# Gated linear attention between two int8 feed-forwards: the gate product and the roots' give-back in bf16 with stacked parts

### What is the reference?

```
x = x + 0.5 * ffn(layernorm(x), rhs)      # int8-rounded rows and columns, 1024 x 1024
x = x + attn(layernorm(x), ...)
x = x + 0.5 * ffn(layernorm(x), rhs)

attn(u):
  q, k, v = u @ Wq, u @ Wk, u @ Wv        # 16 heads, 32 keys, 64 values each
  gk = log_sigmoid(u @ Wgk1 @ Wgk2 + bgk2) / 16     # Wgk1: 1024 x 16, Wgk2: 16 x 512
  h  = h * exp(gk) + k v^T ;  o = (q * 32**-0.5) h  # scan over time
  g  = u @ Wg
  o  = o * rsqrt(mean(o * o over a head) + 1e-5) * gnw * g * sigmoid(g)
  return o @ Wo
```

### What does the change do?

The front rounds keep the float32 gate product, with the float32 weights now in a borrowed piece of WG. In the main rounds a float32 matmul with SUM adds the 8 partial sums and leaves them in 8 groups of 16 rows; ScalarE rounds the result to bf16 (`act_zh`), and VectorE turns every second group of 16 into the low part (`dve_zlow`; PICK holds -1 on those rows and 0 elsewhere). WG2 holds high parts in some rows and low parts in others, so that a single bf16 product of 64 stacked rows sums high and low products. The roots go the same way: ScalarE writes them to ZB in bf16, VectorE replaces two rows of each group of 32 by low parts (`dve_rsl`), and BACK adds high and low. The give-backs stand a few matmuls later in the products around them. `dve_rsl` of tile 1 stands between the statistics of the next round's two tiles. GNP's, Wgk1's and the other small loads stay; Wgk2 is loaded later, one chunk of Wv waits for the first split of Wv, and the split of Wg waits for the last float32 gate product at its piece 12.

```diff
-    WG2 = sb("WG2", KD)
+    WG2 = sb("WG2", KD, BF16)
-    BACK = sb("BACK", 128)
+    BACK = sb("BACK", 128, BF16)
+    SUM = sb("SUM", 128)
+    PICK = sb("PICK", 3)
+    ZB = sb("ZB", 256, BF16)
+    WG2F = WG[:, 14 * D:15 * D].bitcast(F32)
+    def pe_zsum(e, r):
+        e.wait_ge(*at("a_z", r))
+        ins = e.matmul(bank(5)[:, 256:512], SUM[:, :], ZS[:, :], start=True, stop=True)
+        done(ins, "t_zs", r)
     def pe_gk(e, r):
-        e.wait_ge(*at("a_z", r))
+        if not is_main(r):
...
+            return
+        e.wait_ge(*at("v_zl", r))
+        e.wait_ge(*at("v_w2"))
         if r > NP:
             e.wait_ge(*at("v_h", r - 1, 1))
-        for mc in range(4):
-            ins = e.matmul(bank(4 + mc // 2)[:, (mc % 2) * 256:(mc % 2 + 1) * 256],
-                           WG2[:, mc * 128:(mc + 1) * 128], ZS[:, :], start=True, stop=True)
+        for m in range(2):
+            for b in range(2):
+                rows, mc = slice(b * 64, (b + 1) * 64), 2 * b + m
+                ins = e.matmul(bank(4 + b)[:, m * 256:(m + 1) * 256], WG2[rows, mc * 128:(mc + 1) * 128],
+                               ZB[rows, :], start=True, stop=True, tile_position=(b * 64, 0))
         done(ins, "t_gk", r)
     def pe_rb(e, r, il):
-        e.wait_ge(*at("a_rs", r, il))
+        e.wait_ge(*at("v_rsl", r, il))
...
-            ins = e.matmul(bank(4 + g)[:, 0:256], BACK[rows, :], ZS[rows, :],
+            ins = e.matmul(bank(4 + g)[:, 0:256], BACK[rows, :], ZB[rows, :],
                            start=True, stop=True, tile_position=(g * 32, 0))
-            pe_v(e, r, 0, 1, between=((8, lambda: pe_rb(e, r - 1, 1)),) if r > NP else ())
+            pe_v(e, r, 0, 1, between=((14, lambda: pe_rb(e, r - 1, 1)),) if r > NP else ())
             pe_z(e, r)
-            pe_v(e, r, 1, 0, between=(...) if r == NP else ())
+            sums = ((6, lambda: pe_zsum(e, r)),)
+            pe_v(e, r, 1, 0, between=sums + (...))
             pe_gk(e, r)
-            pe_g(e, r, 3, between=((24, lambda: pe_ms(e, r, 0)), (40, lambda: pe_rb(e, r, 0))))
+            pe_g(e, r, 3, between=((24, lambda: pe_ms(e, r, 0)), (44, lambda: pe_rb(e, r, 0))))
-        pe_wo(e, 0, between=((24, lambda: pe_ms(e, NR - 1, 1)), (34, lambda: pe_rb(e, NR - 1, 1))))
+        pe_wo(e, 0, between=((24, lambda: pe_ms(e, NR - 1, 1)), (38, lambda: pe_rb(e, NR - 1, 1))))
     def dve_stats(e, n):
         for il in range(2):
+            if il == 1 and n - 1 > NP:
+                dve_rsl(e, n - 2, 1)
+    def dve_zlow(e, r):
+        e.wait_ge(*at("a_zh", r))
+        done(e.scalar_tensor_tensor(ZB[:, :], ZB[:, :], PICK[:, 1:2], bank(5)[:, 256:512], ALU.mult, ALU.add),
+             "v_zl", r)
+    def dve_rsl(e, r, il):
+        e.wait_ge(*at("a_rs", r, il))
+        done(e.scalar_tensor_tensor(ZB[:, :], ZB[:, :], PICK[:, 2:3], ZS[:, :], ALU.mult, ALU.add), "v_rsl", r, il)
     # vector_body, main rounds
             if r > NP:
                 dve_ofl(e, r - 1, 1)
+            dve_zlow(e, r)
             dve_min(e, r)
...
             dve_am(e, r, 1)
+            dve_rsl(e, r, 0)
             dve_or(e, r, 0)
+    def act_zh(e, r):
+        e.wait_ge(*at("t_zs", r))
+        done(e.copy(ZB[:, :], bank(5)[:, 256:512]), "a_zh", r)
     def act_rs(e, r, il):
-        done(e.activation(ZS[:, :], ZS[:, :], AF.Exp, scale=-0.5), "a_rs", r, il)
+        e.activation(ZS[:, :], ZS[:, :], AF.Exp, scale=-0.5)
+        e.drain()
+        done(e.copy(ZB[:, :], ZS[:, :]), "a_rs", r, il)
     # scalar_body, main rounds
                 act_ofh(e, r - 1, 1)
+            act_zh(e, r)
             act_v(e, r, 1, 0)
```

More of the change, by code:

```diff
@@ L118, in build_program @@
     WQS = [(AM, GS)[c // 4][:, (c % 4) * KD:(c % 4 + 1) * KD] for c in range(8)]
-    WVS = [WG[:, c * 2 * D:(c + 1) * 2 * D].bitcast(F32) for c in range(8)]
+    WVS = [WG[:, c % 7 * 2 * D:(c % 7 + 1) * 2 * D].bitcast(F32) for c in range(8)]
+    WG2F = WG[:, 14 * D:15 * D].bitcast(F32)
     STG = [QT[:, 0:512], QT[:, 512:1024], KHN[:, :]]
@@ L172, in build_program @@
     signal("t_f1", [(0, il, h) for h in range(2) for il in range(2)] + halves(fronts[2:]))
+    for nm in ("t_zs", "a_zh", "v_zl"):
+        signal(nm, mains)
     for nm in ("t_z", "t_gk", "a_z", "a_abs", "a_l", "a_ep", "v_m", "v_bc", "a_istd"):
@@ L185, in build_program @@
         signal(nm, halves(main))
-    for nm in ("t_ms", "a_rs", "t_rb"):
+    for nm in ("t_ms", "a_rs", "v_rsl", "t_rb"):
         signal(nm, main)
@@ L193, in build_program @@
         signal(nm, tiles)
-    for nm in ("g_const", "v_const", "v_w1", "v_aa", "t_abc", "a_abc", "v_yh"):
+    for nm in ("g_const", "v_const", "v_w1", "v_w2", "v_aa", "t_abc", "a_abc", "v_yh"):
         signal(nm, [()])
@@ L217, in build_program @@
     d_uth, d_utl = [sem("d_uth0"), sem("d_uth1")], [sem("d_utl0"), sem("d_utl1")]
-    d_small, d_o = sem("d_small"), sem("d_o")
+    d_small, d_o, d_w2 = sem("d_small"), sem("d_o"), sem("d_w2")
     d_wo = [sem(f"d_wo{i}") for i in range(4)]
@@ L475, in pe_z @@
         done(ins, "t_z", r)
+    def pe_zsum(e, r):
+        e.wait_ge(*at("a_z", r))
+        ins = e.matmul(bank(5)[:, 256:512], SUM[:, :], ZS[:, :], start=True, stop=True)
+        done(ins, "t_zs", r)
     def pe_gk(e, r):
-        e.wait_ge(*at("a_z", r))
+        if not is_main(r):
+            e.wait_ge(*at("a_z", r))
+            e.wait_ge(d_w2, 16 * 8)
+            for mc in range(4):
+                ins = e.matmul(bank(4 + mc // 2)[:, (mc % 2) * 256:(mc % 2 + 1) * 256],
+                               WG2F[:, mc * 128:(mc + 1) * 128], ZS[:, :], start=True, stop=True)
+            done(ins, "t_gk", r)
+            return
+        e.wait_ge(*at("v_zl", r))
+        e.wait_ge(*at("v_w2"))
         if r > NP:
             e.wait_ge(*at("v_h", r - 1, 1))
-        for mc in range(4):
-            ins = e.matmul(bank(4 + mc // 2)[:, (mc % 2) * 256:(mc % 2 + 1) * 256],
-                           WG2[:, mc * 128:(mc + 1) * 128], ZS[:, :], start=True, stop=True)
+        for m in range(2):
[3 more added lines that the diff above has]
+                               ZB[rows, :], start=True, stop=True, tile_position=(b * 64, 0))
         done(ins, "t_gk", r)
@@ L698, in tensor_body @@
                 pe_ms(e, r - 1, 1)
-            pe_v(e, r, 0, 1, between=((8, lambda: pe_rb(e, r - 1, 1)),) if r > NP else ())
+            pe_v(e, r, 0, 1, between=((14, lambda: pe_rb(e, r - 1, 1)),) if r > NP else ())
             pe_z(e, r)
-            pe_v(e, r, 1, 0, between=((12, lambda: pe_state(e, 0)), (24, lambda: pe_state(e, 1))) if r == NP else ())
+            sums = ((6, lambda: pe_zsum(e, r)),)
+            pe_v(e, r, 1, 0, between=sums + (
+                ((12, lambda: pe_state(e, 0)), (24, lambda: pe_state(e, 1))) if r == NP else ()))
             pe_gk(e, r)
@@ L754, in dve_setup @@
         for c in range(2):
-            e.memset(MEAN[c * 64:(c + 1) * 64, c:c + 1], 1.0 / DV)
+            for k in range(2):
+                e.memset(MEAN[c * 64:(c + 1) * 64, 2 * k + c:2 * k + c + 1], 1.0 / DV)
             for i in range(4):
                 rows = slice(i * 32, (i + 1) * 32)
-                e.tensor_copy(BACK[rows, c * 64:(c + 1) * 64],
-                              IDF[rows, i * 32 + c:i * 32 + c + 1].broadcast_to([32, 64]))
+                e.tensor_tensor(BACK[rows, c * 64:(c + 1) * 64],
+                                IDF[rows, i * 32 + c:i * 32 + c + 1].broadcast_to([32, 64]),
+                                IDF[rows, i * 32 + 2 + c:i * 32 + 3 + c].broadcast_to([32, 64]), ALU.add)
         def mean(il):
@@ L822, in dve_setup @@
         rounded(7)
-        e.memset(AMC[:, 0:4], 0.0)
+        e.drain()
+        e.memset(carry(0), 0.0)
     def row(il):
@@ L951, in carry, with dve_parts @@
     def carry(r):
-        return AMC[:, (r % 2) * 4:(r % 2 + 1) * 4]
+        return AMC[:, 32 + (r % 2) * 4:32 + (r % 2 + 1) * 4]
+    def dve_parts(e):
+        sixteen = AMC[:, 0:16]
+        e.tensor_reduce(sixteen, IDF[:, :].rearrange("p (b j) -> p j b", j=16), AX.X, ALU.add)
+        e.tensor_reduce(AMC[:, 16:20], IDF[:, :].rearrange("p (b j) -> p b j", j=32)[:, :, 16:32], AX.X, ALU.add)
+        e.tensor_reduce(AMC[:, 20:24], IDF[:, :].rearrange("p (b j) -> p b j", j=32)[:, :, 2:4], AX.X, ALU.add)
+        e.tensor_reduce(PICK[:, 1:2], IDF[:, :].rearrange("p (a b j) -> p b a j", b=2, j=32)[:, 1], AX.XY, ALU.add)
+        e.drain()
+        e.tensor_copy(SUM[:, :].rearrange("p (b j) -> p b j", j=16), sixteen.unsqueeze(1).broadcast_to([128, 8, 16]))
+        for k in range(2):
+            e.tensor_reduce(PICK[:, 2 * k:2 * k + 1], AMC[:, 16 + 4 * k:20 + 4 * k], AX.X, ALU.add)
+        e.drain()
+        e.tensor_scalar(PICK[:, :], PICK[:, :], -1.0, None, ALU.mult)
+        e.wait_ge(d_w2, 16 * 8)
+        e.tensor_copy(WG2[:, :], WG2F)
+        e.drain()
+        done(e.scalar_tensor_tensor(WG2[:, :], WG2[:, :], PICK[:, 0:1], WG2F, ALU.mult, ALU.add), "v_w2")
+    def dve_zlow(e, r):
```

(20 more changed lines are left out.)

### What did one profiled run look like?

The page is one execution under the profiler, slowest core; times in us unless marked ns, Lnnn a source line. Parts: engine busy times, 40 slices in busy tenths (PEclk is TensorE's granted clock), DMA queues, the critical chain, the costliest instruction groups (busy, mean ns, idle before and its releaser), DMA issues.

```text
span 1110.8 us, 22418 instructions; the slowest of 8 cores (1104.6 to 1111.0 us)
## 1 busy us (share of the span) xinstructions
PE 1050.5 (95%) x8598; PEld 681.7 (61%) x8598; DVE 664.6 (60%) x1106; ACT 349.4 (31%) x596; POOL 173.5 (16%) x278
## 2 busy tenths in 40 slices
PE   4777988999999999999999999999999999999997
PEld 3353654678578478578578568668768644444443
DVE  6966879544744744645645655555432376666666
ACT  3644443214414414424323433432436510000000
POOL 0888777000000000000000000000005200000000
PEclk9889989999999999999999999999999999999999
DMA  8353346121320411311311212310206324344432
GB/s 261 111 171 77 77 105 161 22 77 27 61 71 18 85 50 38 67 50 59 58 58 59 58 40 77 58 39 39 47 31 210 114 58 133 133 133 133 133 114 94
DMA packets 99063, 94.56 MB, mean 85 GB/s; under 512 B 78480, under 2 KB 78480, under 8 KB 98960
## 3 DMA queue, kind: packets, MB, share of 16 engines
q1 hardware_dynamic: 80496, 83.71, 26.1%
q10 hardware_dynamic: 17184, 5.25, 2.6%
q0 software_dynamic: 1280, 4.20, 1.2%
HBM read 49.61 MB, written 25.17 MB: 67 GB/s over the span
## 4 chain that ended last, share of the span: by engine, by line
PE 84%; DVE 5%; DMA 4%; DVEq 3%; issue 2%; ACT 2%; ACTq 0%; POOL 0%; POOLq 0%; SPq 0%
PE PS L498 18%; PE PS L518 15%; PE PS L642 15%; PE PS L452 14%; PE PS L398 5%; PE PS L663 4%; PE PS L482 2%; DMA UTH<-BC 2%; PE PS L571 2%; PE PS L590 1%; PE PS L417 1%; PE PS L611 1%; PE PS L598 1%; PE PS L622 1%; DVE XS L925 1%
## 5 line engine op out<-in xcount | busy, mean ns | idle before, releaser
L642 PE MATMUL PS<-WV,WQ 128*128 128x512 bf16 x768 | 168.2, 379 | 0.0
L642 PEld LDWEIGHTS PS<-WV,WQ 128*128 128x128 bf16 x768 | 74.9, 98 | 90.8 <-issue 0.7
L518 PE MATMUL PS<-UTH,WG 128*128 128x256 bf16 x1024 | 129.1, 273 | 0.0
L452 PE MATMUL PS<-WV,UTH 128*128 128x512 bf16 x512 | 117.4, 379 | 4.9 <-DMA UTH<-BC 4.9
L1623 POOL TENSOR_SCALAR HBD<-HS,PAR 128x256 f32<-128x256 f32 x32 | 18.0, 575 | 594.1 <-PE PS L598 447.1
L518 PEld LDWEIGHTS PS<-UTH,WG 128*128 128x128 bf16 x1024 | 97.5, 98 | 18.8 <-issue 6.0
L498 PE MATMUL PS<-UTH,WK 128*128 128x256 bf16 x704 | 89.4, 276 | 0.0
L452 PEld LDWEIGHTS PS<-WV,UTH 128*128 128x128 bf16 x512 | 47.5, 98 | 65.4 <-issue 13.0
L498 PEld LDWEIGHTS PS<-UTH,WK 128*128 128x128 bf16 x704 | 69.5, 99 | 12.3 <-issue 0.6
L398 PE MATMUL PS<-WF,UQT 128*128 128x512 bf16 x320 | 73.0, 379 | 1.4 <-ACT UQT L1242 1.4
L518 PE MATMUL PS<-UTL,WG 128*128 128x256 bf16 x512 | 66.3, 273 | 0.0
(11 more groups left out here) (226 smaller groups left out, 1729.2 us busy)
## 6 DMA issues: line engine op xcount, KB each, us to landing
XS<-x SPq DMA_DIRECT2D x20, 512.0 KB, 4.0
x2s<-XS SPq DMA_DIRECT2D x16, 512.0 KB, 2.7
os<-OFS SPq DMA_DIRECT2D x16, 512.0 KB, 2.7
WK<-x2s SPq DMA_DIRECT2D x16, 512.0 KB, 3.5
WQ<-os SPq DMA_DIRECT2D x16, 512.0 KB, 4.1
y<-WK SPq DMA_DIRECT2D x15, 512.0 KB, 2.6
WG<-wf SPq DMA_DIRECT2D x8, 512.0 KB, 15.1
WG<-wv SPq DMA_DIRECT2D x8, 512.0 KB, 11.3
```

Source lines behind the costliest of these rows:

```text
L452: ins = e.matmul(ps, x[:, dt * 256 + il * 128:dt * 256 + (il + 1) * 128], WV[:, c:c + 512], start=(n == 0), stop=(n == 23))
L518: ins = e.matmul(ps[:, m * 256:(m + 1) * 256], WG[:, c:c + 128], x[:, dt * 256:(dt + 1) * 256], start=(n == 0), stop=(n == 23))
L642: ins = e.matmul(ps, OT[t % 4][:, b:b + 128], WV[:, c:c + 512], start=(n == 0), stop=(n == 23))
```

### How long did it take before?

| | |
|---|---|
| median of 3 runs | 1113.46 us |
| the profiled execution's own time | 1113.49 us |
| span of the core shown | 1110.8 us (cores 1104.6 to 1111.0) |
| PE busy | 1050.5 us, 95% |
| DVE busy | 664.6 us, 60% |
| ACT busy | 349.4 us, 31% |
| chain that ended last | PE 84%, DVE 5%, DMA 4%, DVE queue 3%, issue 2%, ACT 2% |
| granted TensorE clock, mean of a core | 0.984 to 0.990 of full speed |

### Faster or slower?

Change in run time: +1.1%.

The changed kernel takes 1125.2 us (median of 4 runs, 1124.19 to 1126.12) against 1113.46 us before: the ratio is 1.0108, with a 95% interval of 1.0093 to 1.0123. It is some 12 us slower. Some executions, such as one of the kernel before at 1179.4 us, are over 3% slower with a lower granted clock on a die, and no comparison here uses them. Its profiled execution took 1126.12 us, with a span of 1124.6 us on core 6.

What follows compares the result with a forecast made beforehand. TensorE was taken as not the only bound: at the gate product a VectorE chain just hides behind it. Five rounds' +5.2 us, less 1.4, 1.0 and 1.9, gave +0.9: 1114.4 us, 8 times in 10 between 1109.5 and 1120.

Steps and rivals of the forecast that it cites:

- no change as the likeliest case: Whole kernel: time within 0.2% of before, chance 0.38, against faster 0.27 and slower 0.35.
- The chain and the wait: Main-round gate product: two new VectorE operations after the output's low part make TensorE stand about 2 us.
- The size per round: Main rounds with the gate product's stall: each 1.05 us longer, five such rounds, +5.2 us.
- TensorE's own saving: Gate product and give-backs: 1.0 plus twice 0.5 us less TensorE work per round, 16 us in eight rounds.
- One round's credit: One main round, TensorE late after a 2.87 us DMA wait: gives back 1.4 us.
- The first main round: First main round: gives 1.0 us.
- The clock was named as a rival: Slow-side rival: a 2 us stall slows the matmuls behind it in five rounds, about 1121 us; slower overall 0.35.
- The last round's 1.9 us: Last main round: VectorE ends well before TensorE needs it, so 1.0 and two give-backs, some 1.9 us, are kept.
- The other side: VectorE's chain starts earlier or its two operations cost under 0.42 us, no stall cost: about 1109 us; faster 0.27.

### Why was the prediction wrong?

The forecast was 1114.4 us, a range of 1109.5 to 1120, no change as the likeliest case. Measured were 1125.2 us, ratio 1.0108: slower, and outside the range.

**Main cause.** The kernel got slower because the bf16 gate product waits for the low part of z, which VectorE makes last in a chain that already ended only 0.12 us before the old product did. In six rounds TensorE stood there 1.7 to 2.0 us, 10.8 us in sum, and behind the first 2.04 us wait it ran at half clock for a while. With that one VectorE operation moved ahead of two others the kernel took 1114.5 us in place of 1125.2. With only a wait for that low part of the output, just ahead in VectorE's order, added to the kernel before, and no work, it took 1124.3 against 1114.2, at a granted clock of 1.00 through the main rounds.

**The chain and the wait: right in kind.** The prediction said that TensorE stands about 2 us before the product, because VectorE's low part of the output ends at 468.63 and two new operations come on top. The waits were 1.69 and 2.04 us. That VectorE works its queue in order is what the timeline shows (the low part of z starts at 300.32 us, when the low part of the output ends, though its input had been ready since 297.13). The Trainium skill, "PSUM — Partial Sum Buffer", section "Engine vs sequencer instructions", says the same of VectorE's and ScalarE's queues: strict first in, first out. The trace agrees, and moving the operation ahead in that order freed the product.

**The size per round: too small.** It was put at 1.05 us for five rounds, 5.2 in all. On core 2 the six rounds from give-back to give-back grew by 3.35, 1.93, 1.30, 0.99, 1.89 and 0.68 us, together 10.1. Of the first, about 1.7 is the clock (5.31 against 3.62 us for sixteen matmuls; on core 5, where the clock stayed up, this round took 88.5 us in place of 90.1 to 90.3). The rest is 8.4, or 1.4 a round. The two least disturbed rounds took 88.2 and 88.3 us; a usual one before took 87.1, so these lost the 1.1 us that was priced, and the others lost more. VectorE's new operations took 0.48, not 0.42, and TensorE met small waits that weren't in the sum: 0.37 us before the sum of z in most rounds, 0.3 for ScalarE before the product that updates the state, up to 0.8 for VectorE's masked product in two rounds. TensorE's own saving was also put a little high: from start to next start the gate product went from 1.72 to 0.33 us, the sum of z takes 0.51 in place of the 0.43 assumed, and a give-back went from 0.65 to 0.22, not from 0.71 to 0.2; that is 1.7 us a round and 14 in all, not 2.0 and 16.

**One round's credit was an accident of one core.** The sum gave back 1.4 us in a round where TensorE was late after a 2.87 us DMA wait. Only core 6 had it (90.0 us from give-back to give-back before, 87.3 to 87.5 on the seven others, 88.2 on all of them after), so on the seven others that round lost 0.7 to 0.9 us. A metric that is the slowest of eight cores can't bank on it.

**The first main round: wrong sign.** The prediction let it gain 1.0 us. From its z product to its gate product it lost 3.8 us on core 6 and 5.5 on core 2; the stretch behind gave 1.1 back, so it lost 2.7 and 4.5. The new float32 sum needs ScalarE's copy of z six matmuls into the next product, and ScalarE makes it behind the inverse deviations of the next round, which wait for VectorE. The copy had been late before too, and hidden. TensorE waited 3.0 us. With the copy put first in that round the kernel took 1122.5 us in place of 1125.2, and with that and VectorE's low part of z moved ahead 1108.6. This is the step that was left out: for each new operation it was asked when its engine reaches it, but not when the input of the new sum is made.

**The clock was named as a rival, but in other rounds and at another price.** Slower matmuls behind the stall, in five rounds, were priced at 1121 us, 1.3 us a round. Half clock came in one of the six, on seven cores, and behind the 3 us wait of the first main round on five. Worked out from the rows it is 1.7 us of the 12 behind the gate product of r = 4, and on a core such as core 2 another 1.8 in the first main round (13.25 us there from z to the product against 11.47 on core 6). So it was a part of the loss and not its main cause: the kernel with the wait alone lost 10 us at full clock.

**The last round's 1.9 us** came as 0.4 from give-back to give-back and 0.4 in the stretch to the end.

**The other side.** The prediction's way to a faster kernel, a stall that costs no round anything, was put at about 1109 us. The kernel does that with both hand-overs moved, the low part of z ahead in VectorE's order and the copy of z ahead in ScalarE's first main round: 1108.6. It is reached by another order of the work, and not by an earlier or cheaper chain as the prediction had it. Of TensorE's 14 us only 5.6 come out there. On core 6 its waits for transposed rows stayed as they were (5.6 us before, 5.7 there), and those for VectorE and ScalarE in the main rounds grew from 2 to 9 us. How much each of these holds back was not tried.

### What carries over to other kernels?

Before a product is given a new input from another engine, find the place in that engine's order where the input is made and read what stands ahead of it: the work that it doesn't need is part of its price. A copy that is harmlessly late for one reader is on the path as soon as an earlier reader is added, so follow every new operand back to its own maker, in the first round as well as in the steady one. When an operation is cheaper but the kernel is slower, move the hand-over before judging the operation: here the same instructions took 1125.2 us in one order and 1108.6 in another.

### What was not expected of the hardware?

With the change, a wait of 2.04 us at the gate product was followed by half clock in round r = 4 on seven of eight cores (granted clock 0.65 over 301 to 305 us on core 6). The same wait of 2.04 us in r = 8 was not, on any core: the granted clock was 1.00 over 657 to 661 us on core 6. But with the copy of z put first in the first main round, and nothing else altered, the same two waits were followed by it on six cores in r = 4 and on five in r = 8. So neither the length of the wait nor its place in the program decides it alone. Waits of 1.69 us were never followed by it in either kernel. The granted clock also stayed at 1.00 around r = 4 with the roots left in float32 (longest wait at the gate product 1.8 us). A wait of 2 to 3 us may cost about 1.7 us more than its length, or nothing; what decides it in these runs stays open.

Four bf16 matmuls on two halves of the rows (64 rows each, 256 columns) took 0.33 us from the first start to the next product, against 1.72 for four float32 ones on all rows. The give-back on four groups of 32 rows fell from 0.65 (442.91 to 443.56) to 0.22 us (364.87 to 365.09).
